# A four-stage metaformer kernel: weight pieces with the tile index innermost, scales by exponent subtraction, and the norm steps of the gate stage in a new order

## The edit

Five things are changed. (1) ScalarE writes the turned piece with the tile index innermost, the scales of a piece are laid out in the same way, and the multiplications by the scales and their inverses run over runs of 8 neighbouring bfloat16 values; the block maximum is read from PSUM. (2) The inverse scale is made by subtracting the exponent bits, in bfloat16, and the rounding constants are such that one pass over the small magnitudes falls away. (3) The mean of the second half of a quarter goes to bank 1 and no longer waits for the norm of the first half. (4) The reciprocal for a quarter's first norm stands between the second and third gate step of the quarter before; centring of the second half stands ahead of the channel maximum. (5) In the last quarter, the FFN's first norm has bank 3 to itself and runs between the plane convolutions, the first gate step stands behind its split, and two waits of the FFN stand at its third hidden tile.

The core of the diff:

```diff
     def ln_mean_direct(pe, n, src, b=0):
-        pe.wait_ge(normed, n + 1)
+        if b != 1:
+            pe.wait_ge(normed, n + 1)
...
     def ln_centre(dve, n, src, b=0):
         dve.wait_ge(mean_ready, n + 1)
+        if b == 1:
+            dve.wait_ge(normed, n + 1)
...
+        pe.wait_ge(sem("quant_step"), i * QSTEPS + 1)                      # turn_piece
...
-        nc.scalar.activation(codes[u % RING][:], turned_bank[u % RING], ACT.Copy).then_inc(turned_kept, 1)
+        nc.scalar.activation(view(codes[u % RING], 0, [PW // P, P], [1, PW // P]),
+                             turned_bank[u % RING].rearrange("p (t k) -> p k t", k=P), ACT.Copy).then_inc(turned_kept, 1)
...
-            mm = nc.tensor.transpose(back_bank[u % RING][:, b * P:(b + 1) * P], codes[u % RING][:, b * P:(b + 1) * P], ident_b[:])
+            mm = nc.tensor.transpose(back_bank[u % RING][:, b * P:(b + 1) * P],
+                                     view(codes[u % RING], b, [PW // P, P]), ident_b[:])
...
-        one.did(nc.vector.tensor_reduce(amax[:], codes[u % RING][:].rearrange("p (a b) -> p a b", b=32), AX.X, ALU.max,
+        one.did(nc.vector.tensor_reduce(view(amax, 0, [1, PW // P], [PW // P, P // 32]),
+                                        turned_bank[u % RING].rearrange("p (t a b) -> p t a b", a=P // 32, b=32), AX.X, ALU.max,
...
-        one.did(nc.vector.tensor_scalar(amax[:], amax[:], 1e-30, None, ALU.max))
+        one.did(nc.vector.tensor_scalar(scale, amax[:].bitcast(U16), 0x7F80, None, ALU.bitwise_and))
-        one.did(nc.vector.tensor_scalar(scl[:, u % RING, :].bitcast(U16), amax[:].bitcast(U16), 0x7F80, None, ALU.bitwise_and))
+        one.did(nc.vector.tensor_scalar(scale, scale, LEAST_SCALE, None, ALU.max))
-        one.did(nc.vector.reciprocal(inv[:], scl[:, u % RING, :]))
+        one.did(nc.vector.tensor_scalar(inv[:].bitcast(U16), scale, -1.0, float(0x7F00), ALU.mult, ALU.add))
-        one.did(nc.vector.tensor_tensor(blocks, blocks, view(inv, 0, [1, NBLK], [0, 32]), ALU.mult))
+        one.did(nc.vector.tensor_tensor(y, y, view(inv, 0, [8, 4], [0, 32], [1, 8]), ALU.mult))
...
-        nc.vector.tensor_scalar(bits[2], bits[2], 0xFFE0, None, ALU.bitwise_and)
...
-        engine.tensor_tensor(blocks, blocks, view(scl, u % RING * NBLK, [1, NBLK], [0, 32]), ALU.mult
+        engine.tensor_tensor(y, y, view(scl, u % RING * NBLK, [8, 4], [0, 32], [1, 8]), ALU.mult
```

```diff
@@ gate_tensor, quarter @@
             turn_taps(q, 0)
+            pe.wait_ge(x_loaded, q * 64 + 64)
+            pe.wait_ge(plane_relu, n + 2)
+            ln_mean_direct(pe, n + 1, lambda ct: X[:, ct, ds(q * QT + TC, TC)], 1)
             ln_spread(pe, n)
-            pe.wait_ge(x_loaded, q * 64 + 64)
-            ln_mean_direct(pe, n + 1, lambda ct: X[:, ct, ds(q * QT + TC, TC)])
...
+            if last:
+                pe.wait_ge(x1_ready, 1)
+                pe.wait_ge(turned_kept, NQ * QP - 1 + RING)
+                ln_mean_direct(pe, nb(0), lambda ct: X[:, ct, 0:TC], 3)
+            image_conv(q, 1)
+            if last:
+                plane_tiles(q, 0, 1)
+                ln_var_direct(pe, nb(0), 3)
+                plane_tiles(q, 0, 0)
+                turn_taps(q, 2)
+                plane_tiles(q, 1, 1)
+                ln_spread(pe, nb(0), 3)
+                turn_back(pe, q, 2)
+                plane_halo(q, 0)
+                turn_back(pe, q, 3)
+                turn_taps(q, 3)
+                plane_tiles(q, 1, 0)
+                plane_halo(q, 1)
@@ gate_vector, quarter @@
-            ln_rstd(dve, q * 2)
+            dve.wait_ge(gated, q + 1)
             norm_end(q, 0)
+            norm_start(q, 1)
             channel_max(q, 0)
-            norm_start(q, 1)
...
             quant_codes(dve, q, 1)
+            ln_rstd(dve, q * 2 + 1)
             channel_stats(q, 0)
-            ln_rstd(dve, q * 2 + 1)
             quant_largest(dve, q, 2)
...
                 second()
+                ln_rstd(dve, q * 2 + 2)
                 third()
@@ ffn_tensor @@
+                if not back and f == 2:
+                    pe.wait_ge(weights_kept, NQ * QP + RING)
+                    pe.wait_ge(cw_kept, NQ + 1)
...
-        pe.wait_ge(weights_kept, NQ * QP + RING)
         pe.wait_ge(plane_relu, NQ * 2 + 2)
-        pe.wait_ge(cw_kept, NQ + 1)
```

More of the change, by code:

```diff
@@ L102, in metaformer_kernel @@
     scl = small("scl", [P, RING, NBLK], BF16)
-    inv = small("inv", [P, NBLK], F32)
+    inv = small("inv", [P, NBLK], BF16)
     assert used[0] <= area
@@ L580, in quant_largest @@
         i = q * QP + u
-        one = Steps(dve, "quant_step", i * QSTEPS)
+        one = Steps(dve, "quant_step", (i + RING) * QSTEPS)
         dve.wait_ge(turned_kept, i + 1 + RING)
-        one.did(nc.vector.tensor_reduce(amax[:], codes[u % RING][:].rearrange("p (a b) -> p a b", b=32), AX.X, ALU.max,
+        one.did(nc.vector.tensor_reduce(view(amax, 0, [1, PW // P], [PW // P, P // 32]),
+                                        turned_bank[u % RING].rearrange("p (t a b) -> p t a b", a=P // 32, b=32), AX.X, ALU.max,
                                         apply_absolute_value=True))
@@ L588, in quant_scales @@
         i = q * QP + u
-        one = Steps(dve, "quant_step", i * QSTEPS + 1)
-        blocks = codes[u % RING][:].rearrange("p (a b) -> p a b", b=32)
+        one = Steps(dve, "quant_step", (i + RING) * QSTEPS + 1)
+        y = view(codes[u % RING], 0, [256, 4], [8, 32], [1, 8])
+        scale = scl[:, u % RING, :].bitcast(U16)
         one.wait()
-        one.did(nc.vector.tensor_scalar(amax[:], amax[:], 1e-30, None, ALU.max))
+        one.did(nc.vector.tensor_scalar(scale, amax[:].bitcast(U16), 0x7F80, None, ALU.bitwise_and))
         one.wait()
-        one.did(nc.vector.tensor_scalar(scl[:, u % RING, :].bitcast(U16), amax[:].bitcast(U16), 0x7F80, None, ALU.bitwise_and))
+        one.did(nc.vector.tensor_scalar(scale, scale, LEAST_SCALE, None, ALU.max))
         one.wait()
-        one.did(nc.vector.reciprocal(inv[:], scl[:, u % RING, :]))
+        one.did(nc.vector.tensor_scalar(inv[:].bitcast(U16), scale, -1.0, float(0x7F00), ALU.mult, ALU.add))
         one.wait()
-        one.did(nc.vector.tensor_tensor(blocks, blocks, view(inv, 0, [1, NBLK], [0, 32]), ALU.mult))
+        one.did(nc.vector.tensor_tensor(y, y, view(inv, 0, [8, 4], [0, 32], [1, 8]), ALU.mult))
+    LEAST_SCALE = float((127 - 100) << 7)
     def quant_codes(dve, q, u):
         i = q * QP + u
-        one = Steps(dve, "quant_step", i * QSTEPS + 5)
+        one = Steps(dve, "quant_step", (i + RING) * QSTEPS + 5)
         y = codes[u % RING]
-        blocks = y[:].rearrange("p (a b) -> p a b", b=32)
         bits = [t[:].bitcast(U16) for t in (y, mag, low)]
@@ L612, in quant_codes @@
         one.wait()
-        nc.vector.tensor_scalar(low[:], mag[:], 0.4375, 0.5625, ALU.min, ALU.add)
+        nc.vector.tensor_scalar(low[:], mag[:], 0.5, 16.0 + 2.0 ** -10, ALU.min, ALU.add)
         nc.vector.tensor_scalar(bits[0], bits[0], 0x8000, None, ALU.bitwise_and)
@@ L621, in quant_codes @@
         one.wait()
-        nc.vector.tensor_scalar(mag[:], low[:], 2.5, 1.0, ALU.min, ALU.subtract).then_inc(magnitude_coded, 1)
+        nc.vector.tensor_scalar(mag[:], low[:], 18.0, 16.5, ALU.min, ALU.subtract).then_inc(magnitude_coded, 1)
         dve.wait_ge(magnitude_coded, i + 1)
@@ L759, in turn_max @@
                 pe.wait_ge(stat_ready, q * 2 + 1)
+            else:
+                pe.wait_ge(centred, q * 2 + 2)
             for i in range(NT):
@@ L824, in quarter @@
             turn_taps(q, 1)
[L825 to L828, removed]
             if last:
                 pe.wait_ge(x1_ready, 1)
-                ln_mean_direct(pe, n + 2, lambda ct: X[:, ct, 0:TC])
-            else:
+                pe.wait_ge(turned_kept, NQ * QP - 1 + RING)
[14 more added lines that the diff above has]
+                plane_halo(q, 1)
+            else:
+                plane_tiles(q, 0, 1, 0)
+                turn_taps(q, 2)
+                pe.wait_ge(hw_relu, n + 2)
                 pe.wait_ge(x_loaded, q * 64 + 128)
                 ln_mean_direct(pe, n + 2, lambda ct: X[:, ct, ds(q * QT + QT, TC)])
[L835 to L838, removed]
+                plane_tiles(q, 1, 1)
+                plane_halo(q, 0)
+                turn_back(pe, q, 2)
                 turn_piece(pe, q + 1, 0)
[L840 to L847, removed]
+                plane_tiles(q, 1, 0)
+                plane_halo(q, 1)
+                turn_back(pe, q, 3)
+                turn_taps(q, 3)
         pe.wait_ge(x_first, 64)
@@ L887, in quarter @@
             xq = X[:, :, ds(q * QT, QT)]
-            pool_eng.wait_ge(gated, q + 1)
+            pool_eng.wait_ge(gated, q + 2)
             nc.gpsimd.tensor_tensor(xq, xq, gate[:], ALU.add).then_inc(x1_ready, 1)
@@ L915, in quarter @@
             n = q * 2
+            ln_std(act, n, 1)
             keep_turned(act, q, 1)
-            ln_std(act, n, 1)
             ln_square(act, n + 1)
@@ L925, in quarter @@
```

(33 more changed lines are left out.)

## What the kernel has to compute

```
x = x + gate_layer(_ln_c(x))                  # changed here
t = _to_tokens(x)
t = t + ffn_mxfp4(_ln_t(t))                   # its weights are quantized in the gate stage
x = _from_tokens(t, x)
x = x + scan_conv(_ln_c(x))                   # untouched
t = _to_tokens(x); t = t + moe_ffn(_ln_t(t))  # untouched

def gate_layer(x):                            # x (64, 512, 7, 7)
    g_hw = _gate(_zpool(x, 1), ...)           # mean and max over channels, 7x7 conv, bn, relu, sigmoid
    g_ch = _gate(_zpool(x, 3), ...)           # mean and max over columns, a (512 x 7) plane
    g_cw = _gate(_zpool(x, 2), ...)           # mean and max over rows, a (512 x 7) plane
    return x * (g_hw[:, None] + g_ch[..., None] + g_cw[:, :, None, :]) * (1.0 / 3.0)

def quantize_to_mxfp4(w, block_size=32):      # blocks of 32 along K; up (512, 2048), down (2048, 512)
    amax = jnp.max(jnp.abs(wb), axis=1, keepdims=True)
    exp = jnp.floor(jnp.log2(jnp.maximum(amax, 1e-30))) - 2.0
    scales = jnp.exp2(exp)
    q = jnp.sign(wb) * FP4_GRID[jnp.digitize(jnp.abs(wb / scales), FP4_MIDS)]
    return q, scales                          # grid 0, 0.5, 1, 1.5, 2, 3, 4, 6
```

## The kernel as it stood

| what | value |
|---|---|
| median of 3 runs | 1754.43 us (1751.55 to 1754.5) |
| profiled execution's own time | 1753.1 us |
| span of its profile | 1751.3 us |
| mean granted TensorE clock | 0.934 |
| PE busy | 1647.1 us (94%) |
| DVE busy | 1101.3 us (63%) |
| ACT busy | 523.5 us (30%) |
| POOL busy | 250.1 us (14%) |

### Its profile

How to read it: one execution, slowest core, us unless ns; L and a number is a source line. 1 busy time by engine, 2 the same in 40 slices (tenths; PEclk the granted TensorE clock), 3 DMA queues, 4 the chain that set the end, 5 groups by cost and what they waited for, 6 DMA issues and landing times.

```text
span 1751.3 us, 25614 instructions
## 1 busy us (share of the span) xinstructions
PE 1647.1 (94%) x9064; PEld 1576.6 (90%) x9064; DVE 1101.3 (63%) x1750; ACT 523.5 (30%) x790; POOL 250.1 (14%) x146
## 2 busy tenths in 40 slices
PE   5969788899999999999979999999999999999996
PEld 3756657699999999999879999999999999999996
DVE  4989889777777777466745565544544455554454
ACT  2233122323344333478753534211111111111110
POOL 1222322212222221000042422000000000000000
PEclk7767576899999999999989999999999999999998
DMA  7442331000000000000001001120010012100797
GB/s 175 108 94 86 79 107 27 17 1 1 0 0 0 0 0 25 25 31 19 0 1 38 19 19 37 43 79 24 24 48 24 24 61 69 41 24 24 67 121 58
DMA packets 111177, 71.63 MB, mean 41 GB/s; under 512 B 74212, under 2 KB 102806, under 8 KB 110998
## 3 DMA queue, kind: packets, MB, share of 16 engines
q1 hardware_dynamic: 106327, 70.87, 18.8%
q10 hardware_dynamic: 4800, 0.09, 0.2%
HBM read 56.70 MB, written 16.19 MB: 42 GB/s over the span
## 4 chain that ended last, share of the span: by engine, by line
PE 88%; DVE 6%; issue 3%; ACT 1%; POOL 0%; ACTq 0%; DVEq 0%; POOLq 0%
PE bank L1484 42%; PE bank L1127 10%; PE bank L1117 10%; PE bank L1306 8%; PE bank L1577 4%; PE bank L789 3%; PE bank L281 2%; PE bank L773 2%; PE bank L324 2%; PE bank L288 1%; PE bank L752 1%; PE bank L275 1%; DVE XN L336 1%; DVE gate L961 1%; PE bank L1864 1%
## 5 line engine op out<-in xcount | busy, mean ns | idle before, releaser
L1484 PE MATMUL bank<-xhi,kwl 128*128 (+1 forms) x1024 | 349.5, 341 | 0.0
L1484 PE MATMUL bank<-xhi,kwh 128*128 (+1 forms) x1024 | 348.3, 340 | 1.2 <-ACT cst L1594 1.2
L1484 PE MATMUL bank<-xlo,kwh 128*128 (+1 forms) x1024 | 348.6, 340 | 0.0
L1907 DVE TENSOR_TENSOR prod<-sgk,bank 128x392 f32<-128x392 f32 x128 | 71.9, 562 | 271.4 <-ACT sgk L1890 271.4
L1890 ACT ACTIVATE sgk<-bank 128x392 f32<-128x392 f32 x128 | 63.8, 498 | 528.3 <-PE bank L1864 272.7
L1484 PEld LDWEIGHTS bank<-xhi,kwh 128*128 128x128 f32 x1024 | 192.7, 188 | 1.4 <-issue 1.4
L1484 PEld LDWEIGHTS bank<-xlo,kwh 128*128 128x128 f32 x1024 | 192.5, 188 | 0.0
L1484 PEld LDWEIGHTS bank<-xhi,kwl 128*128 128x128 f32 x1024 | 192.2, 188 | 0.0
L1127 PE MATMUL bank<-HH,wq 128*128 128x392 f32 x512 | 184.4, 360 | 5.3 <-DVE HL L1192 5.3
L1117 PE MATMUL bank<-XH,wq 128*128 128x392 f32 x512 | 172.1, 344 | 3.0 <-DVE XH L972 3.0
L1127 PE MATMUL bank<-HL,wq 128*128 128x392 f32 x512 | 174.2, 340 | 0.0
(11 more groups left out here) (216 smaller groups left out, 2861.7 us busy)
## 6 DMA issues: line engine op xcount, KB each, us to landing
cwraw<-in_L_conv_conv_w SPq DMA_DIRECT2D x16, 576.0 KB, 3.8
kraw<-in_L_ffn_w_gate SPq DMA_DIRECT2D x16, 512.0 KB, 3.6
kraw<-in_L_ffn_w_up SPq DMA_DIRECT2D x16, 512.0 KB, 4.8
y_d<-XC SPq DMA_DIRECT2D x8, 784.0 KB, 3.9
fin<-y_d SPq DMA_DIRECT2D x8, 784.0 KB, 8.1
out<-fin SPq DMA_DIRECT2D x32, 196.0 KB, 10.7
X<-in_x SPq DMA_DIRECT2D x12, 392.0 KB, 6.3
raw<-in_L_ffn_up_kernel SPq DMA_DIRECT2D x8, 512.0 KB, 5.3
```

The costliest lines, as they stand in the source:

```text
L1484: mm = nc.tensor.matmul(dst, w(t), v(t), start=t == 0 and k == 0, stop=t == n - 1 and k == 2)
L1907: nc.vector.tensor_tensor(prod[:, f, :], sgk[:, f, :], banks[2 + f][:, 0:TC], ALU.mult).then_inc(k_prod, 1)
```

## On the chip

Faster: a run takes 0.99% less time than it did.

The changed kernel took 1737.6 us (1735.47 to 1737.95) against 1754.47 us before (four runs of each): a ratio of 0.9901, with a 95% interval of 0.9889 to 0.9913. That is 17 us less, where 24 were forecast.

What follows compares the result with a forecast made beforehand. The prediction took the gate stage to be bound by a chain alternating between TensorE and VectorE, neither always busy. It counted 5.5 us a quarter, 22 for four, plus 3 at the stage's end: 1730 us, between 1714 and 1744.

Steps and rivals of the forecast that it cites:

- The last quarter's end: Last plane halo to the FFN's second run of matmuls: the norm moves between the plane convolutions, counted as 3 us.
- The gap of 10.5 us: From the last plane halo's end (317.48) to the FFN's second matmuls (328.03 us), read as square root, spread, product and split.
- The overlap of spread and third gate step: Gate stage: with the reciprocal ahead of the third gate step (3.42 us), the first spread (2.04 us) overlaps it, saving 2 us.
- The mean in its own bank: Gate stage: TensorE's second-half mean (5.25 us) runs before the spread; about half of it, 2.5 us, counted as saved.
- The quantization: Two scale multiplications on a quarter's chain go from 1224 to 692 ns, 0.53 us each, about 1 us.
- Four quarters: Gate stage: the summed saving of 5.5 us a quarter applies to all four quarters, 22 us.
- The slower rival: Strided copies and back-transposes cost a microsecond more apiece (32 us) and early waits hold up TensorE: 1764 us, chance 0.04.
- the early waits: TensorE's new early waits hold up its instruction list; part of the slower case of 1764 us.

## Review

### Why the prediction was right, and where it was not

The forecast was 1730 us in a range of 1714 to 1744, faster with a chance of 0.93. The kernel took 1737.6 us, a ratio of 0.9901 (0.9889 to 0.9913). The direction and the range held. The gain was forecast 7 us too large, from errors both ways: 22 us were counted for four quarters, where 10 were measured, and 3 for the end of the last one, where 7 were. That the total came so near is in part luck.

**What made it faster.** The 17 us have two parts. With the last quarter's end and the FFN's entry put back, the kernel took 1743.21 us, so the new end, which takes the FFN's first norm out of the serial row behind the last plane, is 7 us of it. The other 10 us come from the stretch between the plane gates and the first coded piece in each quarter, where TensorE and VectorE wait for each other: from the first spread (the one for the norm of the quarter's first half) to that piece of weights, ready to be turned back, it takes 12.0 us in place of 16.2, and a quarter 71.5 in place of 75.65. In the traces VectorE's wait of 2.27 us for the second half's mean is gone, the spread takes 0.96 us at a granted clock of 1.00 where it took 2.04 at 0.50, since the mean now runs right ahead of it, and the passes of the quantization take 0.9 us less. The other kernels bear that out: in the four that have the mean ahead of the spread, the first spreads of the second to fourth quarter took 1.0 to 1.2 us, and in the four that do not, 2.0.

These 10 us have no single owner. The old quantization in the new order took 1735.41 us, which is the whole gain of the change. The new quantization alone in the old order took 1745.08 us, 8 us of gain. With the new quantization and the new order, but the old end of the last quarter, the kernel took 1743.21 us, only 2 us less than that, and the intervals of the two overlap. The new order with the old quantization and the old end was not run; its 18 us less the 7 of the end leave 11, an estimate. So within the quarters either the new order or the cheaper quantization brings most of the 10 us, and the other adds little. The mean back in bank 0, with the reciprocal ahead of the third gate step, took 1739.2 us; the reciprocal back behind that step, with the mean in bank 1, took 1734.19 us. No run had both of these undone with the new end kept.

**The last quarter's end: right mechanism, wrong size.** The prediction counted 3 us for taking the norm out of the gap behind the last plane halo. It measured 7. The norm's matmuls do take TensorE's time among the convolutions, as it said; but the serial row from the start of the last plane's activation to the FFN's first activation shrank from 14.9 us with the old end to 4.1. The gap of 10.5 us that the prediction started from also held 2.2 us of the plane's activation (317.50 to 319.71 us), which stay.

**The overlap of spread and third gate step: failed.** The prediction counted 2 us a quarter because the reciprocal now stands ahead of VectorE's third gate step, so that TensorE could spread it during that step. With the reciprocal put back behind the step the kernel was no slower (1734.19 us). The reciprocal is there at 239.88 us, but TensorE's list has the second half's mean (5.23 us) ahead of the spread, and that mean starts only at 238.69, behind a transpose that waits for ScalarE's copy of the tap weights. The spread starts at 243.92 us, and VectorE, done with the third step, waits 1.77 us for it. With the spread ahead of the mean and the channel maximum back ahead of the centring, the kernel took 1722.15 us, 14 us less than the changed kernel. I had read the two gains, mean ahead and spread ahead, as independent; both want the same few microseconds of one in-order engine.

**The mean in its own bank: about the size, but not to be added.** The prediction counted 2.5 us a quarter, 10 us in all, for a mean that no longer waits for the first half's norm. VectorE's wait for the mean ahead of the centring, 2.27 us before, is gone in the changed kernel. From the second gate step to the first coded piece the stretch takes 22.9 us with the new quantization in the old order, 21.3 with the mean in bank 0 and the early reciprocal, and 20.1 with the mean in bank 1, whether the reciprocal is early or late. So by these single traces the own bank is worth 2.8 us there beside the late reciprocal and 1.2 beside the early one, whose 1.6 us it swallows; undone alone it cost 3 us in the whole kernel. What fails is not the term but adding it to the others.

**The quantization: right rate, no gain here.** The multiplication by the inverse scales went from 1224 to 692 ns, the rate of the addition of two bfloat16 tiles, and the one by the scales likewise. The prediction gave the two of them on the chain 1 us a quarter. In the old order the cheaper quantization gave 8 us in all; in the new one nothing. Between the first and the second gate step VectorE took 3.1 us with the old quantization in the new order and 2.95 in the changed kernel, since 0.46 of that is now a wait for ScalarE's activation of a plane; and the 1.0 us saved between spread and coded piece was given back: the mean at the lower clock level (0.50) took 5.23 us, with the old quantization 3.91 at 0.69. The Trainium skill, "VectorE: DVE Perf Modes", section "What auto-detection actually checks", says that the doubled rate for two tensors wants every tensor 16 bits wide with a step of one. The trace agrees: the old multiplication by the scales was bfloat16 throughout, but with the scale repeated along the innermost axis, and took 1224 ns; with runs of 8 it takes 692.

**Four quarters: failed.** The prediction multiplied its sum by four. The first spreads of the second, third and fourth quarter came 0, 4.3 and 8.4 us earlier than before, so the first quarter gained nothing in these traces. In the first quarter the product waited 4.53 us for the spread that the mean delays, 2.12 before, and at its end the transpose of the tap weights waited for their load, with the mean behind it.

**The slower rival:** it put 1764 us on strided copies and back-transposes a microsecond slower apiece (its 32 us on 1730 make 1762; the early waits had no figure of their own). ScalarE's copy took 1016 ns a piece and 1019 before. The back-transposes, which now read their pieces in steps of 16 bytes, took 1.07 us a group of 8 where they took 1.03, both at a granted clock of 0.50; their weight loads went from a median of 103 to 148 ns each, nearly all of it beside the matmuls.

### What to carry to other kernels

When several edits shorten one stretch of a chain that goes back and forth between engines, don't add them up: write down each in-order engine's list for that stretch and see which of its items the chain passes last. Work moved earlier on an in-order engine helps only if it doesn't stand ahead of what the chain waits for; here the spread ahead of the mean, with the channel maximum ahead of the centring, was worth 14 us, nearly as much as the whole change. An edit that earns nothing beside another may still shorten the chain once the other is undone (by the traces, the early reciprocal: 0 and 1.6 us of one stretch), so a single undo says little about what it is worth by itself.

### What the runs showed of the hardware

Between 88 and 254 us of every kernel, TensorE's granted clock moves between two levels, 0.5 and 1.0 (1.2 and 2.4 GHz). From first spread to first spread its mean is 0.68 to 0.71 in all kernels but the one with the spread ahead of the mean, which has 0.75, although PE is busy for four fifths of that time or more. In the changed kernel's third quarter it is 0.69, with PE busy 63.11 of 71.54 us (start and end, length, busy time of PE, PEld, DVE, ACT and POOL, the clock, the DMA share and GB/s):

```profile
172.38:243.92 71.54, 63.11 (x331) 51.79 (x329) 61.03 (x80) 19.94 (x23) 19.14 (x9) 0.69 0.37 94
```

The 32 variance matmuls of one half took 5.18 us at the lower level and 2.69 at the upper one (start, us and what, in the changed kernel):

```profile
258.79 5.18 PE bank L289 x32
...
288.43 2.69 PE bank L289 x32
```

The Trainium skill, "TensorE: Matmul & The Clock Gate", section "What's actually happening", gives the same two levels and no step between them; the trace agrees where a window reads between them, as 0.69 or 0.76, if the clock changed level inside it. This moved single terms by 1 to 2 us a quarter, as much as the terms themselves: the mean took 5.23 us at 0.50 where the kernel with the old quantization took 3.91 at 0.69, and with the spread ahead of the mean 2.0 of the 3.2 us that a quarter gained lie in a window whose clock went from 0.50 to 0.76. The prediction's sum left it out.

A wide add on GpSimd and the FFN's first hidden tiles on VectorE met in both kernels: the subtraction that takes 0.57 us alone took 7.09 us (from 342.66 us before, 323.90 after) while GpSimd added the gate to the images (6.90 us from 342.44 before, 6.88 from 323.67 after). So the FFN's entry still stalls there, and the change moved the stall by 18.8 us without shortening it. No run moved the add to try it.
